# Expert attention: scores from q and k in high and low parts, three passes, with VectorE writing the low parts

**Profile.** One profiled execution on the slowest core, in us unless ns is written; L12 is line 12 of the kernel. 1 busy time (PEld: TensorE's weight loads), 2 busy tenths in 40 slices (PEclk: granted clock), 3 DMA queues, 4 the chain that ended last, 5 costly groups with the idle time before them and its releaser, 6 DMA issues. The chain is left out here.

```text
span 3616.1 us, 51017 instructions
## 1 busy us (share of the span) xinstructions
PE 3174.6 (88%) x16640; PEld 2118.7 (59%) x16640; DVE 2152.7 (60%) x4638; ACT 1573.6 (44%) x2705; POOL 896.2 (25%) x1150
## 2 busy tenths in 40 slices
PE   6899999999986555899997999999998999986998
PEld 3334434434432443676774278888887677756887
DVE  3898898898896434656554144444445444445544
ACT  2666656656663212444443133343333555543221
POOL 2333343334332000444442000000000455550000
PEclk8999999999999666999997589999999899997999
DMA  2000000000000102010112000000000100011000
GB/s 88 3 4 1 3 3 0 3 3 0 3 1 1 33 23 65 22 41 21 28 30 56 0 4 3 3 3 3 3 3 29 52 6 6 3 39 49 6 6 26
DMA packets 88113, 61.03 MB, mean 17 GB/s; under 512 B 54800, under 2 KB 76560, under 8 KB 87504
## 3 DMA queue, kind: packets, MB, share of 16 engines
q1 hardware_dynamic: 88016, 59.93, 5.5%
HBM read 41.03 MB, written 8.39 MB: 14 GB/s over the span
## 5 line engine op out<-in xcount | busy, mean ns | idle before, releaser
L1726 POOL TENSOR_SCALAR x_weights<-x_weights,x_sums 128x256 f32<-128x256 f32 x256 | 231.7, 923 | 1061.5 <-DVE x_sums L1763 1061.5
L632 DVE SCALAR_TENSOR_TENSOR a_w<-a_w,a_sinks 128x256 f32<-128x256 f32 (+1 forms) x1024 | 466.3, 515 | 3.2
L434 ACT ACTIVATE a_e<-psum 128x1536 f32<-128x1536 f32 x128 | 185.7, 1451 | 391.3 <-PE psum L401 391.1
L318 PE MATMUL psum<-a_w,a_v 128*17 128x512 f32 x512 | 268.1, 605 | 87.3 <-DVE a_sumT L623 69.6
L1028 POOL TENSOR_SCALAR f_weights<-f_weights,f_sums 128x256 f32<-128x256 f32 x256 | 232.2, 924 | 271.0 <-DVE f_sums L1258 271.0
L476 POOL TENSOR_SCALAR_AFFINE_SELECT a_w<-a_w 128x512 f32<-128x512 f32 x256 | 180.1, 725 | 383.6 <-DVE a_w L651 383.5
L1455 ACT ACTIVATE a_weights<-psum,a_negmax 128x1024 f32<-128x1024 f32 x128 | 142.6, 1114 | 292.9 <-DVE a_negmax L1495 292.9
L399 PE MATMUL psum<-a_qT,a_kT_head 128*128 128x512 f32 x512 | 252.7, 617 | 7.7 <-DVE a_w L651 5.0
L1429 PE MATMUL psum<-a_v,a_turned_w 128*128 128x128 f32 x2048 | 248.3, 275 | 0.0
L651 DVE SCALAR_TENSOR_TENSOR a_w<-a_e,psum 128x1536 f32<-128x1536 f32 x128 | 223.9, 1749 | 26.8 <-ACT a_e L436 24.2
L1429 PEld LDWEIGHTS psum<-a_v,a_turned_w 128*128 128x128 f32 x2048 | 238.1, 192 | 0.0
(11 more groups left out here) (300 smaller groups left out, 6914.7 us busy)
## 6 DMA issues: line engine op xcount, KB each, us to landing
a_xnT<-all_xnT_all SPq DMA_DIRECT2D x16, 256.0 KB, 2.3
x_ctxT<-in_x_ctxT SPq DMA_DIRECT2D x16, 256.0 KB, 2.7
f_xnT<-all_xnT_all SPq DMA_DIRECT2D x16, 256.0 KB, 2.3
f_pv_rows<-f_pv SPq DMA_DIRECT2D x8, 512.0 KB, 3.1
f_pv_groups<-f_pv_rows SPq DMA_DIRECT2D x8, 512.0 KB
f_w<-in_f_w SPq DMA_DIRECT2D x2, 2048.0 KB, 10.2
all_x_all<-in_x SPq DMA_DIRECT2D x1, 2048.0 KB, 8.7
a_wq<-in_a_wq SPq DMA_DIRECT2D x2, 1024.0 KB, 10.1
```

What stands on the lines that cost most here:

```text
L318: pe.matmul(psO[0:DH + 1, :], v1[:, 0, u, :], w[:, u % RING, half * 512:(half + 1) * 512], start=True, stop=False)
L434: act.activation(e[:, j % 2, :], psS[j % 2], ACT.Exp).then_inc(exp_done, 1)
L632: ins = dve.scalar_tensor_tensor(part, part, sinks[:, r * NH + u:r * NH + u + 1], part, ALU.is_ge, ALU.mult)
L1726: ins = pool.tensor_scalar(w, w, sums[:, k, h, t:t + 1], None, ALU.mult)
```

**Timings so far.**

- median of 3 runs: 3630.28 us (3628.88 to 3631.56)
- profiled execution, its own time: 3617.86 us
- span of its profile: 3616.1 us
- TensorE matmuls busy: 3174.6 us, 88%
- VectorE busy: 2152.7 us, 60%
- ScalarE busy: 1573.6 us, 44%
- GpSimd busy: 896.2 us, 25%
- 1500 to 1600 us: TensorE, VectorE, ScalarE, GpSimd busy: 91.96, 66.37, 46.04, 46.06 us
- 1600 to 1700 us: the same: 96.23, 51.97, 45.74, 45.42 us

**Reference program.**

```python
q = jnp.einsum('btc,hdc->bhtd', x, Wq)            # H=16, DH=64
k = jnp.einsum('btc,hdc->bhtd', x, Wk)
gate_v = jnp.einsum('btc,hec->bthe', x, Ws)
w, sel = jax.lax.top_k(gate_v, K)                 # K=2 of E=8
mix_v = jnp.einsum('bthk,bthke->bthe', jax.nn.sigmoid(w), jax.nn.one_hot(sel, E))
proj_v = jnp.einsum('btc,edc->bted', x, Wv)
v = jnp.einsum('bthe,bted->bhtd', mix_v, proj_v)
scores = jnp.einsum('bhid,bhjd->bhij', q * scale, k)
probs = jax.nn.softmax(scores, axis=-1)
attn = jnp.einsum('bhij,bhjd->bihd', probs, v)
gate_o = jnp.einsum('btc,hec->bthe', x, Wd)
_, sel_o = jax.lax.top_k(gate_o, K)
mask_o = jax.nn.one_hot(sel_o, E).sum(axis=3)
res = jnp.einsum('bthe,bthd,efd->bthf', mask_o, attn, Wo).sum(axis=2)
```

**Modification.** ScalarE now copies q (scaled) and k out of the bank as float32r, the high part, and VectorE subtracts that from the same bank into a low part. The scores are three products of float32r, high by high, high by low and low by high, added in the bank, in place of one product of float32. The item counts as taken (qk_taken) after VectorE's step; a new semaphore qk_high stands between ScalarE and VectorE.

```diff
-        qT, kT = s.sb("qT", [P, SPAIRS, T]), s.sb("kT", [P, SPAIRS, T])
+        qT, kT = ([s.sb(f"{n}_{part}", [P, SPAIRS, T], F32R) for part in ("hi", "lo")] for n in ("qT", "kT"))
...
+        scale_of = (SDH ** -0.5, 1.0)
...
                         for t in range(TT):
-                            for h in range(2):
-                                rows = slice(SDH * h, SDH * h + SDH)
-                                ins = pe.matmul(psum[:, S0 + h, t * T:(t + 1) * T], qT[rows, p, t * P:(t + 1) * P],
-                                                kT[rows, p, :], start=True, stop=True)
+                            for k, (l, r) in enumerate(((0, 0), (0, 1), (1, 0))):
+                                for h in range(2):
+                                    rows = slice(SDH * h, SDH * h + SDH)
+                                    ins = pe.matmul(psum[:, S0 + h, t * T:(t + 1) * T], qT[l][rows, p, t * P:(t + 1) * P],
+                                                    kT[r][rows, p, :], start=(k == 0), stop=(k == 2))
...
-                            act.activation((qT, kT)[i % 2][:, 2 * m:2 * m + 2, :],
+                            act.activation((qT, kT)[i % 2][0][:, 2 * m:2 * m + 2, :],
                                            psum[:, bank, :].rearrange("p (j t) -> p j t", j=2),
-                                           ACT.Copy, scale=(SDH ** -0.5 if i % 2 == 0 else 1.0)).then_inc(qk_taken, 1)
+                                           ACT.Copy, scale=scale_of[i % 2]).then_inc(qk_high, 1)
...
-                    if kind == "gate":
+                    if kind == "qk":
+                        m = i // 2
+                        dve.wait_ge(qk_high, bb * QK_ITEMS + i + 1)
+                        hi, lo = (part[:, 2 * m:2 * m + 2, :] for part in (qT, kT)[i % 2])
+                        dve.scalar_tensor_tensor(lo, here.rearrange("p (j t) -> p j t", j=2), scale_of[i % 2],
+                                                 hi.bitcast(F32), ALU.mult, ALU.subtract).then_inc(qk_taken, 1)
+                    elif kind == "gate":
```

More of the change, by code:

```diff
@@ L970, in switch_attention @@
             s.sem(n) for n in ("regathered", "regather_taken", "u_ready", "uT_taken", "out_ready", "out_taken"))
-        pool_passed = s.sem("pool_passed")
+        pool_passed, qk_high = s.sem("pool_passed"), s.sem("qk_high")
         block = stack.enter_context(nc.Block())
```

**Predicted.** TensorE was taken to set the pace for most of a batch, VectorE at pairs 1 and 2. 33 us lost less 5 gained gave 28 us more: 3657 us predicted, with 3642 to 3669 holding it 8 times in 10.

**Effect.** The edit cost 0.99% of the run time.

The changed kernel took 3655.32 us (3648.77 to 3669.83, seven runs). The kernel before, run on the same chips, took 3622.56 us (3611.62 to 3631.56, seven runs with the three of the first table). The ratio of the mean times is 1.0099, with a 95% interval of 1.0073 to 1.0124: slower by about 1%, or 33 us between the medians. The forecast was 27 us more than the first median of 3630.28.

What follows compares the result with a forecast made beforehand.

Steps and rivals of the forecast that it cites:

- the two pairs with the search: Expert attention, pairs 1 and 2: VectorE's copies start 1.6 and 3.2 us later, 4.8 us a batch, 33 us over seven batches.
- One step of the argument: VectorE's eight added operations a batch, about 0.7 us each: each stands ahead of VectorE's other copies of its pair.
- TensorE's gain: Scores in the expert attention: 1.14 to 0.98 us a pair, some 10 us over 64 pairs, 5 us expected to count.
- slack at the other pairs: Expert attention, pairs other than 1 and 2: VectorE has slack, so no loss was counted there.
- 28 us net: Expert attention: 33 us lost at pairs 1 and 2, less 5 us that TensorE gains.
- The other side: Unseen slack takes up VectorE's delay at pairs 1 and 2, leaving only TensorE's gain: 3621 us; chance of faster 0.06.

**Why the prediction held in direction and mechanism, and where it was short.**

**The main cause.** The loss comes from VectorE's subtraction, and most of it from where it stands in VectorE's order. The subtraction waits for ScalarE's high part, which comes behind four exponentials, and everything behind it in VectorE's order waits too. With VectorE's subtraction alone, and float32 scores as before, the kernel took 3658.08 us and the expert attention lost 36.6 us, against 34.1 us with the whole change (from VectorE's first copy of the gates in the stage to its last row maximum). With just two of the eight subtractions of a batch moved behind the copies that TensorE waits for, the kernel took 3642.87 in place of 3655.32 us (23.8 us over the kernel before that ran beside it, in place of 32.8), and the time from the first row maximum to the last fell from 508.97 to 493.92 us, where it was 484.11 before the change. With all subtractions at the end of their pair nothing was gained (506.73 us), and the trace shows why: the bank that the subtraction frees was then freed too late, and TensorE waited 29.1 us for the low parts of k. Most is a sum of two runs: 15.1 us came back with the two subtractions moved, and 6.5 in the stage with more banks at its start (below), of 34.1; no run has both.

**Right: the two pairs with the search, 1.6 and 3.2 us.** The prediction said that at pair 1 the copies of the mix, and at pair 2 the copy of the spread values, would start 1.6 and 3.2 us later. In a steady batch the intervals between row maxima grew from 10.81 to 12.21 us at pair 1 and from 7.56 to 10.50 at pair 2, so 1.4 and 2.9; over the seven batches with a search the two pairs lost 31.0 us, where the prediction had 33. TensorE's waits for the spread values went from 1.2 us in all to 21.0, of which 3.3 in each of six batches. One step of the argument is too wide: not each subtraction stands ahead of VectorE's other copies of its pair, as those at pairs 3, 4 and 5 stand behind all but the attention copy.

**Right in kind, less in effect: TensorE's gain.** The scores of a pair went from 1.14 to 0.98 us, as the prediction had read from the same loop in the last cross attention. Where TensorE sets the pace the pair got 0.16 us shorter (7.28 to 7.12). The prediction took 5 us of this as counting. Between VectorE's subtraction alone, with float32 scores, and the whole change lie 2.5 us in the stage; in batch 1 the changed kernel was 1.8 us slower than that kernel, behind longer waits and at the lower clock (granted 0.50 to 0.52). With the three passes alone, and no low parts, the kernel was as fast as before (ratio 0.9993, 0.9973 to 1.0013): three batches each lost 1.4 us at pair 3 and batch 1 another 2.6 at pair 0, all at a lower clock, where the kernel before had lost 1.5 us in one batch.

**Right: slack at the other pairs.** The prediction said that VectorE has slack there. Pair 3 lost 0.65 us and pair 4 gave 1.1 us back, of which 0.2 is TensorE's own gain, as with float32 scores and the subtraction alone it gave 0.9. Pairs 5 to 7 lost nothing. The prediction's 28 us net are to be set against the 24.9 us lost from first to last maximum, plus the 3.2 us that pair 0 of the first batch gave back for another reason (below): 28.1. That they meet so closely is in part luck, as TensorE's gain counted for less than 5 us and batch 1 lost 2.3 us at pair 0, which no step of the prediction had.

**Wrong: the first body was left out of the sum.** The prediction counted seven batches with a search and nothing for what runs ahead of the first: the first body, which makes the first q and k and runs a search of its own. There, before the change, ScalarE freed the bank of the q projection while VectorE was busy with both ranks of the search. After it, the bank waits for VectorE: TensorE stood for 7.1 us, then ran the next projection at the lower clock (granted 0.50; 3.78 in place of 1.99 us). The first row maximum came 9.2 us later. Of this 3.2 us came back at pair 0 of the first batch, whose interval shrank from 16.21 to 13.02 us, where TensorE's wait for the mix blocks from memory was 6.1 us in place of 8.6; so the net is 6.0 us. With a bank of its own for each of the four items the first maximum was back at 15.22 us after the gate copy (15.18 before, 24.41 changed), and the kernel took 3649.33 us, 6.0 less, with 6.5 us less in the stage. This missing term of 6.0 us is why the stage lost 34.1 us and not the 28 forecast.

**The number.** The predicted 3657 us lies beside the measured 3655.32, but part of that is luck. The prediction added 27 us to 3630.28; beside the changed kernel the one before took 3622.56, so the loss was 33 us, six more than forecast. (Its sum of 28 would have given 3658.)

**The other side did not come.** It would have needed slack behind VectorE's copies at the two search pairs. TensorE already waited for them before the change (7.9 us in all for the mix results, 11.6 for the attention copies), so most of the delay of a later copy went into the time.

**What to carry to other kernels.**

An operation with a wait on a third engine has two costs, its length and the place where it makes its own engine stand. Look in each pair or stage for the one where that engine already sets the pace, and put the wait behind what others need from it, but ahead of the next use of the buffer that it frees: here the place of two subtractions was worth 9 to 12 us of 33, by the kernel before beside each run and by the medians themselves. And when the release of a buffer passes from one engine to another, ask what the new one is doing at the start and the end of the stage, where the steady state's slack does not hold.

**What the hardware showed that I had not expected.**

TensorE's granted clock fell behind many waits of 2 to 3.3 us, and the work behind them took up to twice as long. The stretches of 3 us around the wait of batch 2, pair 2, in the changed kernel (pair 2 waits from 1595.4 to 1598.7 us; window, length, busy us and instructions of TensorE, its weight loads, VectorE, ScalarE, GpSimd, then granted clock, DMA share and GB/s):

```profile
1593.00:1596.00 3.00, 1.97 (x16) 1.73 (x16) 1.96 (x4) 1.09 (x5) 0.84 (x1) 1.00 0.00 0
1596.00:1599.00 3.00, 0.29 (x1) 0.30 (x2) 1.64 (x3) 2.24 (x6) 2.78 (x4) 0.90 0.00 0
1599.00:1602.00 3.00, 3.00 (x4) 0.88 (x3) 2.86 (x5) 0.00 (x0) 0.00 (x0) 0.53 0.00 0
1602.00:1605.00 3.00, 2.91 (x28) 2.04 (x28) 2.93 (x5) 0.60 (x1) 0.00 (x0) 1.00 0.00 0
```

From 1599 to 1602 us the granted clock is 0.53, close to the lower of its two levels (1.2 in place of 2.4 GHz); four matmuls that take 1.98 us at full clock took 3.50. TensorE was idle for 3.3 us ahead of them. The same wait of 3.3 us stands in batches 1 to 6, and in batches 3 and 5 the four matmuls behind it still took 1.98 to 1.99 us. Pair 2 took 10.28 us in these two and 10.50 to 10.66 in batches 2, 4 and 6, so there the lower clock cost 0.2 to 0.4 us, as VectorE's search behind the same copy lasted longer. In batch 1 it cost more: four matmuls took 3.78 us and the eight behind them 1.98 in place of 1.08, and pair 2 took 11.67 us. The Trainium skill, "TensorE: Matmul & The Clock Gate", section "What's actually happening", has the clock set by how busy the array has been lately, with just these two levels; by that, the trace agrees. With the three passes alone the clock fell behind a wait of 1.96 us in three batches and not behind the same wait in three others, and before the change behind one of 1.79 us in one batch of six. So the length of the wait alone does not tell whether the clock falls; what decides it, these runs do not show. A wait in a TensorE-bound stage can thus cost more than its length, and 0.16 us saved on TensorE can be lost again to it; that this is what evened out the kernel with the three passes alone is read from the 1.4 us steps at pair 3 and the 2.6 us at pair 0 of batch 1, and no run was made that holds the clock up.
